# Reordering the last head's fill work, two prologue steps and the last output tile of a fused attention and adapter layer

## The diff under test

In the last head the order of the fill units goes from A, T, B(0), B(1) to A, B(0), T, B(1); T keeps its number in the count of evicted units. In the prologue, the token-wise turn of tile 0 goes from the end of the third weight part to its middle, and that of tile 6 into the middle of V tile 12, with the variance product of tile 7 behind that tile and the turn of tile 7 behind V tile 13. The last of the 32 output tiles is computed in two halves of 256 tokens, each with its own bank, matmuls, addition and store.

```diff
--- before.py
+++ after.py
@@ -49,7 +49,7 @@
         if h < 12:
             units += [("V", 4 * (h % 4) + i, 16) for i in range(4)]
         return units
-    return [("A", t, 4) for t in range(8)] + [("T", 0, 2)] + [("B", s, 16) for s in range(2)]
+    return [("A", t, 4) for t in range(8)] + [("B", 0, 16), ("T", 0, 2), ("B", 1, 16)]
 
 
 def ticks_after(h, t):
@@ -415,8 +415,8 @@
                 e.tensor_mul(attn_s[:, h * SO:(h + 1) * SO], PAV[:], rec_s[:]).then_inc(s_norm, 1)
 
             def evict(h, i):
-                n = UNITS_BEFORE[h] + i
                 kind, idx, _ = slot_units(h)[i]
+                n = UNITS_BEFORE[h] + (8 if kind == "T" else i)
                 src = bank(6 + n % 2)
                 e.wait_ge(t_unit, n + 1)
                 if kind == "K":
@@ -455,7 +455,7 @@
             collapse(255)
             normalise(15)
             e.wait_ge(d_bb, 16)
-            for u in range(32):
+            for u in range(31):
                 j = u // 2
                 e.wait_ge(t_y, u + 1)
                 e.wait_ge(d_xr[u % 4], 16 * (u // 4 + 1))
@@ -463,6 +463,14 @@
                     e.wait_ge(d_y[u % 4], 16 * (u // 4))
                 e.scalar_tensor_tensor(yout(u), ybank(u), bb_s[:, j:j + 1], xres(u),
                                        ALU.add, ALU.add).then_inc(s_y, 1)
+            for half in range(2):
+                part = slice(half * TW, (half + 1) * TW)
+                e.wait_ge(t_y, 32 + half)
+                if half == 0:
+                    e.wait_ge(d_xr[3], 16 * 8)
+                    e.wait_ge(d_y[3], 16 * 7)
+                e.scalar_tensor_tensor(yout(31)[:, part], ybank(31 + half)[:, 0:TW], bb_s[:, 15:16],
+                                       xres(31)[:, part], ALU.add, ALU.add).then_inc(s_y, 1)
 
         @block.scalar
         def _(e):
@@ -541,13 +549,18 @@
                     if h >= 1 and t == 1:
                         recip(h - 1)
             recip(15)
-            for u in range(32):
+            for u in range(31):
                 j, s = u // 2, u % 2
                 e.wait_ge(s_y, u + 1)
                 e.dma_start(out=y_d[j * 128:(j + 1) * 128, s * 512:(s + 1) * 512], in_=yout(u)
                             ).then_inc(d_y[u % 4], 16)
+            for half in range(2):
+                o = SO - 2 * TW + half * TW
+                e.wait_ge(s_y, 32 + half)
+                e.dma_start(out=y_d[15 * 128:16 * 128, o:o + TW], in_=yout(31)[:, half * TW:(half + 1) * TW]
+                            ).then_inc(d_y[3], 16)
             for i in range(4):
-                e.wait_ge(d_y[i], 16 * 8)
+                e.wait_ge(d_y[i], 16 * (9 if i == 3 else 8))
 
         @block.tensor
         def _(e):
@@ -646,6 +659,8 @@
             for part in range(4):
                 e.wait_ge(d_wv[part], 16)
                 for t in range(4):
+                    if part == 2 and t == 2:
+                        by_token(0)
                     if part % 2 == 0:
                         e.wait_ge(s_cen, 2 * (t // 2) + part // 2 + 1)
                     for c in range(4 * part, 4 * part + 4):
@@ -658,7 +673,6 @@
                     variance(0)
                     square_parts(1)
                 if part == 2:
-                    by_token(0)
                     variance(1)
             e.wait_ge(d_wk[0], 16)
             both(pro_kq("K", 0))
@@ -721,11 +735,13 @@
             next(unit)
             square_parts(7)
             both(unit)
+            unit = pro_v(12)
+            next(unit)
             by_token(6)
+            both(unit)
             variance(7)
-            both(pro_v(12))
+            both(pro_v(13))
             by_token(7)
-            both(pro_v(13))
             both(pro_v(14))
             both(pro_kq("K", 3))
             both(pro_v(15))
@@ -895,6 +911,19 @@
                     last = e.matmul(out, lhsT=wslot(n % 8)[:, h * 128:(h + 1) * 128],
                                     rhs=attn_s[:, h * SO + s * 512:h * SO + (s + 1) * 512],
                                     start=False, stop=(h == H - 1))
+                last.then_inc(t_y, 1)
+
+            for half in range(2):
+                e.wait_ge(s_y, 24 + half)
+                out = ybank(31 + half)[:, 0:TW]
+                o = SO - 2 * TW + half * TW
+                for c in range(NC_):
+                    e.matmul(out, lhsT=wslot(30 % 8)[:, c * 128:(c + 1) * 128], rhs=xn4[:, 2 + half, c, :],
+                             start=(c == 0), stop=False)
+                e.matmul(out, lhsT=bw_s[:, 15 * 128:16 * 128], rhs=ht_s[:, o:o + TW], start=False, stop=False)
+                for h in range(H):
+                    last = e.matmul(out, lhsT=wslot(31 % 8)[:, h * 128:(h + 1) * 128],
+                                    rhs=attn_s[:, h * SO + o:h * SO + o + TW], start=False, stop=(h == H - 1))
                 last.then_inc(t_y, 1)
 
     return nc
```

## The computation

```python
xn = layernorm(x)                                  # (4, 2048, 2048), over the last axis
q, k, v = (split_heads(xn @ W.T) for W in (Wq, Wk, Wv))          # 16 heads of 128
attn = softmax(q @ k.T * 128 ** -0.5) @ v
base = xn @ W_base.T + b_base
expert = argmax(xn @ router_W.T)                   # one of 8 for each token
h = (xn @ A.T) * onehot(expert)                    # rank 16 for each expert
y = x + merge_heads(attn) @ Wo.T + base + 2 * h @ Bw
```

## The kernel as it stood

| what | value |
|---|---|
| time, median of 3 runs (lowest, highest) | 1142.46 us (1067.02, 1255.91) |
| the profiled execution: its time, its span | 1068.68 us, 1066.7 us |
| granted TensorE clock, all cores | 0.999 to 1.000 of full speed |
| TensorE matmul busy | 1041.0 us, 98% |
| TensorE weight load busy | 476.5 us, 45% |
| VectorE, ScalarE, GpSimd busy | 356.3, 368.7, 52.3 us |
| chain that ended last | TensorE 97%, DMA 2% |

### Profiler output for the unedited kernel

How to read it: one execution, slowest core, us unless ns; L and a number is a source line. 1 busy time by engine, 2 the same in 40 slices (tenths; PEclk the granted TensorE clock), 3 DMA queues, 4 the chain that set the end, 5 groups by cost and what they waited for, 6 DMA issues and landing times.

```text
span 1066.7 us, 14364 instructions; the slowest of 8 cores (1064.4 to 1066.7 us)
## 1 busy us (share of the span) xinstructions
PE 1041.0 (98%) x5112; PEld 476.5 (45%) x5112; DVE 356.3 (33%) x543; ACT 368.7 (35%) x338; POOL 52.3 (5%) x102
## 2 busy tenths in 40 slices
PE   2999999999999999999999999999999999999998
PEld 1444444444444444444444444444445444444443
DVE  2266333333334343333333333344445210111011
ACT  2356234343434434343434444355556400000000
POOL 5000100000010000000000000001000000000000
PEclk9999999999999999999999999999999999999999
DMA  9992360202034210202520202112522177676721
GB/s 130 171 168 49 51 108 1 40 1 40 1 57 63 41 28 13 41 1 40 80 40 1 40 3 38 35 46 29 90 40 41 21 176 149 150 149 146 148 89 40
DMA packets 27779, 69.15 MB, mean 65 GB/s; under 512 B 2880, under 2 KB 11072, under 8 KB 27712
## 3 DMA queue, kind: packets, MB, share of 16 engines
q0 software_dynamic: 14112, 51.42, 29.7%
q1 hardware_dynamic: 8992, 8.43, 2.7%
q10 hardware_dynamic: 4608, 8.39, 2.0%
HBM read 111.26 MB, written 8.39 MB: 112 GB/s over the span
## 4 chain that ended last, share of the span: by engine, by line
PE 97%; DMA 2%; DVE 0%; issue 0%; POOL 0%; DVEq 0%; POOLq 0%
PE PPJ L764 19%; PE PPJ L783 16%; PE PAV L838 10%; PE P L821 10%; PE PPJ L773 10%; PE P L895 5%; PE P L738 5%; PE PAV L895 3%; PE PAV L738 3%; PE PPJ L738 3%; PE PPJ L895 3%; PE PPJ L618 2%; PE PAV L618 2%; DMA w_s<-wv 2%; PE PAV L630 1%; PE PAV L652 1%
## 5 line engine op out<-in xcount | busy, mean ns | idle before, releaser
L539 ACT ACTIVATE p_s<-P,c_s 128x1024 bf16<-128x1024 f32 x256 | 284.5, 1113 | 396.7 <-PE P L821 332.6
L764 PE MATMUL PPJ<-xn_s,w_s 128*128 128x512 bf16 x960 | 228.1, 379 | 0.0
L410 DVE TENSOR_TENSOR sum_s<-sum_s,p_s 128x1024 bf16<-128x1024 bf16 x240 | 164.7, 686 | 109.1 <-ACT p_s L539 108.6
L783 PE MATMUL PPJ<-w_s,xn_s 128*128 128x512 bf16 x768 | 179.5, 379 | 0.0
L821 PE MATMUL P<-q_s,k_s 128*128 128x512 bf16 x512 | 152.3, 379 | 0.0
L838 PE MATMUL PAV<-p_s,v_s 128*128 128x512 bf16 x512 | 151.9, 379 | 0.2 <-DVE attn_s L415 0.2
L764 PEld LDWEIGHTS PPJ<-xn_s,w_s 128*128 128x128 bf16 x960 | 94.0, 98 | 113.2
L783 PEld LDWEIGHTS PPJ<-w_s,xn_s 128*128 128x128 bf16 x768 | 75.1, 98 | 90.6
L773 PE MATMUL PPJ<-xn_s,w_s 128*128 128x512 bf16 x480 | 113.9, 379 | 0.0
L821 PEld LDWEIGHTS P<-q_s,k_s 128*128 128x128 bf16 x512 | 49.9, 98 | 60.6 <-issue 0.9
L838 PEld LDWEIGHTS PAV<-p_s,v_s 128*128 128x128 bf16 x512 | 49.7, 98 | 59.0 <-issue 1.1
(11 more groups left out here) (85 smaller groups left out, 566.7 us busy)
## 6 DMA issues: line engine op xcount, KB each, us to landing
xn_s<-x POOLq DMA_DIRECT2D x16, 512.0 KB, 43.8
w_s<-wv POOLq DMA_DIRECT2D x16, 512.0 KB, 13.8
w_s<-wk POOLq DMA_DIRECT2D x16, 512.0 KB, 6.7
w_s<-wq POOLq DMA_DIRECT2D x16, 512.0 KB, 9.2
v_s<-x SPq DMA_DIRECT2D x32, 256.0 KB, 4.3
w_s<-wb POOLq DMA_DIRECT2D x16, 512.0 KB, 6.3
w_s<-wo POOLq DMA_DIRECT2D x16, 512.0 KB, 7.1
y<-v_s ACTq DMA_DIRECT2D x32, 256.0 KB, 3.8
```

Of the source, the lines that this page charges most:

```text
L410: e.tensor_add(sumbuf(h), sumbuf(h), pbuf(g)).then_inc(s_coll, 1)
L539: e.activation(pbuf(g), PS[turn(h, t) % 2][:], AF.Exp, bias=c_s[:, 0:1], scale=SCALE).then_inc(a_turn, 1)
L764: last = e.matmul(two(out), lhsT=wk(h + 1, c), rhs=xslice(c, idx), start=(c == 0), stop=(c == NC_ - 1))
L783: last = e.matmul(out, lhsT=xtok(c, idx), rhs=wv(c), start=(c == 0), stop=(c == NC_ - 1))
```

## Expected

TensorE, busy 98% of the span, was taken to bound the kernel end to end. Terms: -1.4 + 0.2 - 0.6 = -1.8 us, from 1067.0 and 1068.7 us; forecast 1065.8 us, range 1062.5 to 1069.5 us.

## Timing with the edit

The edit hardly moved the run time (-0.15%).

| what | before | changed |
|---|---|---|
| time, median of 22 runs each | 1068.01 us | 1066.41 us |
| ratio to before, 95% interval | | 0.9985 [0.9979, 0.9992] |
| profiled execution, span of the slowest core | 1066.7 us (core 7) | 1064.5 us (core 3) |
| TensorE matmul busy, matmuls | 1041.0 us, 5112 | 1041.0 us, 5145 |
| VectorE, ScalarE busy | 356.3, 368.7 us | 356.7, 368.4 us |

The change makes the kernel 1.6 us faster (0.15%; the interval is 0.9 to 2.2 us).

The account below looks back on a forecast made before the run.

Parts of the forecast that it names:

- its two starting values: Whole kernel before the change: 1067.0 us, the lowest time, and 1068.7 us in the profiled execution.
- The prologue saves 1.4 us: Prologue: the moved transposes give the deviations' copy matmuls to hide behind, so two variance-product waits, 1.4 us in all, go.
- The wait in the last head only changes its owner, and the transposes' eviction adds 0.2 us: Last head: base product inherits the transposes' 1.15 us wait; second base product needs the transposes' eviction, adding 0.2 us.
- The tail saves 0.6 us: After the last matmul: shorter addition on 256 columns (about 0.42 us) and half the store's bytes (0.3 us) save 0.6 us.
- The strongest way to the other side: Last output tile: halved matmuls expose each 0.1 us weight load, 66 cost 6.5 us, kernel slower, near 1072 us.

## Review

### Why the prediction was right

The forecast of 1065.8 us, in a range of 1062.5 to 1069.5 us, met 1066.41 us, and the direction and size of the gain were right: -1.8 us forecast, -1.6 us measured (ratio 0.9985, interval 0.9979 to 0.9992). The range says little, since it also holds no change at all (1067.0 to 1068.7 us); and the prediction does not say how 1065.8 us follows, as -1.8 us from its two starting values gives 1065.2 and 1066.9 us.

The main cause is the prologue. There two matmuls of one column turn the deviation of a tile of tokens into bank 3 of PSUM (the memory that matmuls write, in eight banks), and VectorE copies it out. The variance product of the next tile writes other columns of bank 3, and the program lets it wait for that copy; it does not read the copy. Before, two variance products waited 0.41 and 0.95 us for the copy, because the turns were issued right before them. With eight matmuls between turn and variance product, both waits are gone; with this part alone the kernel was 1.3 us faster (1067.31 us, ratio 0.9988, interval 0.9979 to 0.9997), and the stretch up to the first K tile fell from 13.22 to 12.68 us on every core. Only the first turn (tile 0) was issued earlier. The second (tile 6) was issued half a unit later, and the variance product that had waited a whole unit later, and this gave the larger gain, 1.08 us of 1.62 us.

Term by term:

- *The prologue saves 1.4 us.* Right, and a little small: its two stretches became 0.54 and 1.08 us shorter, 1.62 us together, on a core that does not wait for x. The idle times of the trace sum to 1.36 us; each understates the lost time by 0.13 us. About half of this is that the idle time is counted from the modelled end of the two turns, 0.20 us after their start, while the next matmul starts 0.13 us after that start when nothing waits. The other half is that the variance product took 0.51 us to the next start behind the wait (38.68 to 39.19 us) and 0.43 us without it (37.78 to 38.21 us).
- *The wait in the last head only changes its owner, and the transposes' eviction adds 0.2 us.* Right in mechanism, too small in size. The base product waited 1.26 us for the last masked adapter product, where the transposes had waited 1.15 us, and with only the last head reordered the heads took 728.48 us instead of 728.03 us. The cost was 0.45 us, not 0.2 us: 0.1 us from the longer inherited wait, and 0.35 us from the new one, which the trace lists as 0.19 us idle. The two score matmuls ahead of it start at 831.53 us and last 0.216 us each in a stream, so the next could have started at 831.96 us, and it started at 832.31 us. This is the same understatement, 0.16 us behind a 512-column matmul (0.379 us to its modelled end, 0.216 us to the next start). That the forecast had this second wait at all was luck: it was drawn from a copy that starts 0.1 us behind the transposes and takes 0.69 us, against four matmuls of 0.22 us, and 0.79 us against 0.88 us leaves no wait. What made one is that the four matmuls began at 831.10 us, VectorE's copy only at 831.37 us, and the base product 0.25 us after the copy's end. Giving the base product a bank that was already free removed the inherited wait, and the heads took 727.08 us: that shows that the bank, not the transposes' place in the order, had held TensorE.
- *The tail saves 0.6 us.* Right. On 256 columns the last addition took 0.48 us instead of 0.75 us (0.42 us was assumed, from an eviction of another kind), and from its start to the span's end 2.6 us passed instead of 3.2 us. The store of 128 KB took 1.8 us from issue to landing, that of 256 KB 2.0 us: halving the bytes takes off a tenth. The Trainium skill, "DMA: Bandwidth & Descriptors", section "Anatomy of one DMA — SWDGE (gpsimd) path", describes a constant of about 2.0 us plus bytes over 436 GB/s, for transfers that GpSimd issues; as an estimate by that page 128 KB less would save 0.3 us, and 256 KB would take 2.6 us. The trace, for stores issued by ScalarE, agrees that halving the bytes saves little, with 0.2 us, but both stores were shorter than by that sum.
- *The strongest way to the other side, exposed weight loads in the halved matmuls, 6.5 us.* It did not happen: 66 matmuls of 256 columns took the time of the 33 of 512, at 0.109 us against 0.216 us each, and with the last tile alone changed the kernel took 1067.88 us (ratio 0.9995, interval 0.9986 to 1.0003). The Trainium skill, "TensorE: Matmul & The Clock Gate", section "Part 2: What happens when you issue a matmul", states that matmuls in a row start one column count apart at 2.4 GHz plus about 2.5 ns, since the drain of one overlaps the fill of the next. The trace agrees: by it 256 columns give 0.109 us and 512 columns 0.216 us, and the granted clock was 1.00 of full speed.

That the stretches of the traces also sum to -1.8 us is in part luck: the prologue saved 0.2 us more than forecast, and the last head cost 0.25 us more, and the two cancel.

What stays open is small. By their ratios the three parts alone change the time by -1.3 us (prologue), +0.5 us (order of the last head) and -0.5 us (last tile); together that is -1.3 us, inside the interval of the whole change (-0.9 to -2.2 us). Only the first has an interval that is clear of no change; the other two rest on the stretches of the traces.

### What to carry to other kernels

A unit that is moved ahead to fill a wait gains nothing if it waits for the same event: look at the buffer that it writes, not only at the data that it reads. In the new order one bank number was worth more (1.4 us) than the order of the units, which alone cost 0.45 us. The waits of the prologue were of this kind too: the variance product waited for a copy that it does not read, out of a bank that it shares. When a small result goes to another engine, put half a unit of other work between it and whatever waits for its copy; issuing the result earlier (0.54 us) and issuing what waits later (1.08 us) both did it. A bank of its own for the small result was not tried. And compare traces by stretches between events that both kernels have, since the spans of slowest cores mix in the arrival of loads.

### What the runs showed that was not expected

- A prologue made faster on TensorE runs into the load of x. Before, two of eight cores waited for the third x tile, 0.26 and 0.32 us; in the changed kernel five did, 0.56 to 1.32 us, and with the prologue alone changed the core that ended last waited 1.31 us. On the five cores of the changed kernel the stretch from the first K tile to the first score took 78.06 to 78.77 us, against 77.27 us without the wait and 78.35 us before, so that most or all of the gain of the second turn was given back there. The core that ended last (core 3) was one of the three that did not wait: its first square product began at 28.98 us, the latest of the eight. There the earlier TensorE keeps its full gain; what a further speed-up of the prologue would bring was not tried.
- The idle time that the trace prints ahead of a matmul is less than the time lost: by 0.13 us where a variance product waited behind one-column matmuls, and by 0.16 us behind a matmul of 512 columns.
